# A fused attention and feed-forward kernel on one core: its first two iterations and the preparation of its weights arranged anew

### What is the reference?

```python
def attention(x, Wq, Wk, Wv, Wp, bp, rel_table):        # x 8 x 1024 x 256, 16 heads of 64
    bias = rel_table[clip(s - t + 16, 0, 32)]           # one value per head and distance
    q, k, v = (einsum('btc,hcd->bhtd', x, W) for W in (Wq, Wk, Wv))
    scores = where(causal, einsum('bhtd,bhsd->bhts', q, k) / 8 + bias, -inf)
    return heads_joined(softmax(scores) @ v) @ Wp + bp

def ffn(x, W_r, W_k, W_v, mu_r, mu_k):
    xr, xk = (mu * x + (1 - mu) * shifted_by_one(x) for mu in (mu_r, mu_k))
    return sigmoid(xr @ W_r.T) * (square(relu(xk @ W_k.T)) @ W_v.T)

x = x + layernorm(attention(layernorm(x), ...))
x = x + layernorm(ffn(layernorm(x), ...))
```

### What does the change do?

It touches what runs before iteration 8, the masking constant, and the bookkeeping of the PSUM banks; the order of the later iterations and of the closing stage stays. The three weight matrices are loaded apart, those of queries and keys ahead of x, and that of values later. The largest values go over the partitions by a transpose, a row maximum and a matmul with ones in place of GpSimd's reduction. ScalarE norms the first tokens, scales the bands, and scales the weights in place before it copies the high part; GpSimd subtracts the low part of all weights but the first pairs' of queries and keys, which VectorE makes. The projections of the first two pairs and the first pair's row maxima are written out in an order of their own and use six PSUM banks. The largest values of the later weights are found in iteration 1 together and their splits stand in iterations 3 to 5. Iterations 0 to 7 get an order of their own on every engine.

```diff
-MASKED = -3.0e38
+MASKED = -2.0 ** 100
...
-SCALES_READY, WP_SCALES_READY, FFN_SCALES_READY = 5, 11, 22
+QK_READY, V_READY, LATE_READY = 4, 8, 25
+LATE = 1
...
+EARLY_TASKS = [("o2", 1, "prev"), ("late", 0, "late"), ("o3", 0, "prev"), ("q0", 1, "qkv"), ("q1", 0, "qkv"),
+               ("o0", 1, "att"), ("v0", 0, "qkv"), ("k0", 1, "qkv"), ("v1", 1, "qkv"), ("o1", 0, "att"),
+               ("k1", 0, "qkv")]
...
+START = [("q0", -2, 2), ("k0", -2, 3), ("q1", -2, 4), ("k1", -2, 5), ("q0", -1, 0), ("q1", -1, 1), ("k0", -1, 0),
+         ("k1", -1, 1), ("v0", -2, 0), ("v1", -2, 1), ("v0", -1, 0), ("v1", -1, 1)]
+START_ORDER, QK_ORDER = ("q0", "k0", "q1", "k1"), ("q0", "q1", "k0", "k1")
...
+        ones, top_diag, top_row = y[0:6, 0:P], y[0:6, P:P + 6], y[0:6, P + 6:P + 7]
+        late_top, late_all = y[:, P + 8:P + 14], y[:, P + 14:P + 20]
...
+        banks = [misc[0][:], misc[1][:], score_ps[1][:, 0], score_ps[1][:, 1], score_ps[0][:, 0], score_ps[0][:, 1]]
+        top_ps = max_ps[:, 0]
+        head_ps = [misc[0][:], misc[1][:], max_ps[:, 1], score_ps[0][:, 1]]
...
+        fill_ps = [max_ps, score_ps[0], score_ps[1], max_ps, score_ps[0], score_ps[1], score_ps[0], score_ps[1], max_ps]
...
-            sp.dma_start(x0, x_rows[0:NB].rearrange("g p c -> p g c")).then_inc(x0_in, 16)
-            sp.dma_start(w_f32, wqkv.rearrange("m (k p) n -> p m k n", p=P)).then_inc(weights_in, 16)
-            load_head(NB)
+            def load_weights(i):
+                sp.dma_start(w_f32[:, i], wqkv[i].rearrange("(k p) n -> p k n", p=P)).then_inc(weights_in[i], 16)
+            load_weights(0)
+            load_weights(1)
+            for half in range(2):
+                rows = slice(half * HALF, (half + 1) * HALF)
+                sp.dma_start(x0[:, rows], x_rows[rows].rearrange("g p c -> p g c")).then_inc(x0_in[half], 16)
...
+            load_weights(2)
+            load_head(NB)
+            held(band_out, 32)
...
+            for k in range(2):
+                sp.dma_start(wp_f32[k], wp[k * H * D // 2:(k + 1) * H * D // 2].rearrange("(k p) n -> p k n", p=P)
+                             ).then_inc(wp_in, 16)
...
+            def turn_tops(case, src, scratch):
+                count = src.shape[1]
+                pe.wait_ge(top_ready, case + 1)
+                pe.transpose(scratch[0:count, 0:P], src, ident[:]).then_inc(top_spread, 1)
+            def spread_tops(case, count, scratch):
+                pe.wait_ge(top_spread, 4 * case + 3)
+                pe.matmul(scratch[:, P:P + count], ones[0:count, :], top_diag[0:count, 0:count], start=True,
+                          stop=True).then_inc(top_spread, 1)
...
+            def first_fill(f):
+                if f == 0:
+                    pe.wait_ge(ones_ready, 3)
+                    pe.wait_ge(band_scaled, 1)
+                    pe.wait_ge(proj_hi, 4)
+                elif f < 3:
+                    pe.wait_ge(proj_lo, 4)
+                elif f < 6:
+                    pe.wait_ge(fill_used, f - 2)
+                elif f == 8:
+                    pe.wait_ge(vec_setup, V_READY - 3)
+                else:
+                    pe.wait_ge(fill_used, f - 1)
+                fill_tile(fill_ps[f], f, -1)
...
+            turn_tops(0, top[:, 0:2], top_ps)
+            spread_tops(0, 2, top_ps)
+            for g in range(5):
                 transpose_heads(g)
+            project_qk("q0", -2, 0, 0)
+            transpose_heads(5)
+            transpose_heads(6)
+            project_qk("k0", -2, 0, 0)
+            transpose_heads(7)
+            project_qk("q1", -2, 0, 0)
+            project_qk("k1", -2, 0, 0)
             pe.wait_ge(cleared, 6)
-            for span in ALL_SPANS:
-                def body(m, par, at, span=span, has=span.has):
...
+            first_fill(0)
+            first_fill(1)
+            first_fill(2)
+            project_qk("q0", -1, P, 0)
+            first_fill(3)
+            transpose_maxima(0, -1)
+            first_fill(4)
+            project_qk("q1", -1, P, 0)
+            first_fill(5)
+            pe.wait_ge(shift_ready[0], 1)
+            turn_tops(1, top[:, 2:3], top_ps)
+            first_fill(6)
+            spread_tops(1, 1, top_ps)
+            project_qk("k0", -1, P, 0)
+            first_fill(7)
+            project_qk("k1", -1, P, 0)
+            first_fill(8)
+            score(-1, 1, 1, 0, -1)
+            transpose_maxima(1, -1)
+            project_v("v0", -2, 0, 0, 0)
+            project_v("v1", -2, 2, 0, 0)
+            project_v("v0", -1, 4, 0, 0)
+            project_v("v1", -1, 6, 0, 0)
...
+            def early(n):
+                m, par, at, has = n // 2, n % 2, n % NPAIR, parts_of(n)
+                pair = (at + LEAD) % NPAIR
+                ring = (n + LEAD) // NPAIR % 2 * T
+                if has["prev"]:
+                    weigh_values(2, m, par, 1)
+                if has["next"]:
+                    fill(m, par, 0, at)
+                if has["att"]:
+                    score(m, par, 0, 1, at)
+                if n == LATE:
+                    late_turn(n)
+                    late_spread(n)
+                if has["prev"]:
+                    weigh_values(3, m, par, 1)
+                if has["qkv"]:
+                    project_qk("q0", n, pair * P, ring)
+                if has["att"]:
+                    score(m, par, 0, 2, at)
+                    score(m, par, 0, 3, at)
+                if has["next"]:
+                    fill(m, par, 1, at)
+                if has["qkv"]:
+                    project_qk("q1", n, pair * P, ring)
+                if has["next"]:
+                    fill(m, par, 2, at)
+                if has["att"]:
+                    score(m, par, 0, 4, at)
+                    score(m, par, 0, 5, at)
+                if has["next"]:
+                    fill(m, par, 3, at)
+                if has["att"]:
+                    weigh_values(0, m, par, 0)
+                if has["qkv"]:
+                    project_v("v0", n, 4 * par, pair // 2 * 2 * P, ring)
+                if has["next"]:
+                    transpose_maxima(0, n)
+                if has["att"]:
+                    score(m, par, 0, 6, at)
+                if has["next"]:
+                    fill(m, par, 4, at)
+                if has["qkv"]:
+                    project_qk("k0", n, pair * P, ring)
+                if has["next"]:
+                    fill(m, par, 5, at)
...
+                if has["qkv"]:
+                    project_qk("k1", n, pair * P, ring)
+                if has["att"]:
+                    score(m, par, 0, 11, at)
+                if has["next"]:
+                    transpose_maxima(1, n)
+                    score(m, par, 1, 0, at)
+...
+            def first_norm(g):
+                act.wait_ge(x0_root, 12 * (g // HALF + 1))
+                act.wait_ge(x0_in[g // HALF], 16)
+                nc.scalar.activation(x0[:, g, :], x0[:, g, :], ACT.Identity, bias=bias0[:, g:g + 1],
+                                     scale=r0[:, g:g + 1]).then_inc(x0_ready, 1)
+            def split_high(i):
+                act.wait_ge(vec_setup, QK_READY)
+                act.wait_ge(weights_in[i], 16)
+                nc.scalar.activation(w_split[:, 0, i, :, 0:FIRST], w_f32[:, i, :, 0:FIRST], ACT.Copy,
                                      scale=w_scale[:, i:i + 1]).then_inc(split_hi, 1)
-            def split_wp_high():
-                act.wait_ge(vec_setup, WP_SCALES_READY)
...
+            def split_values():
+                act.wait_ge(vec_setup, V_READY)
+                act.wait_ge(weights_in[2], 16)
+                nc.scalar.activation(w_f32[:, 2], w_f32[:, 2], ACT.Copy, scale=w_scale[:, 2:3]).then_inc(rest_scaled, 1)
+                act.wait_ge(rest_scaled, 2)
+                nc.scalar.copy(w_split[:, 0, 2, :, 0:FIRST], w_f32[:, 2, :, 0:FIRST]).then_inc(split_hi, 1)
+            def split_rest(i):
+                rest = w_f32[:, i, :, FIRST:H * D]
+                if i == 1:
+                    nc.scalar.activation(rest, rest, ACT.Copy, scale=w_scale[:, 1:2]).then_inc(rest_scaled, 1)
+                    act.wait_ge(rest_scaled, 1)
+                elif i == 0:
+                    act.wait_ge(q_scaled, 1)
+                nc.scalar.copy(w_split[:, 0, i, :, FIRST:H * D], rest).then_inc(split_hi, 1)
+            def scale_band(pairs):
+                act.wait_ge(vec_setup, QK_READY)
+                act.wait_ge(band_in, 16 * 8)
+                nc.scalar.activation(band_bf[:, pairs], band[:, pairs], ACT.Copy, scale=band_unit[:]).then_inc(band_scaled, 1)
+            def scale_bandT(heads):
+                act.wait_ge(vec_setup, QK_READY)
+                act.wait_ge(bandT_in, 16 * 4)
+                nc.scalar.activation(bandT[:, heads], bandT[:, heads], ACT.Copy, scale=band_unit[:]).then_inc(band_scaled, 1)
...
+            split_high(0)
+            split_high(1)
+            first_norm(0)
+            first_norm(1)
+            first_norm(2)
+            first_norm(3)
```

(258 more changed lines are left out.)

1328 lines of the change are left out of this document (751 added, 577 removed).

### Where does the old version spend its time?

How to read it: one execution, slowest core, us unless ns; L and a number is a source line. 1 busy time by engine, 2 the same in 40 slices (tenths; PEclk the granted TensorE clock), 3 DMA queues, 4 the chain that set the end, 5 groups by cost and what they waited for, 6 DMA issues and landing times. The chain is left out here.

```text
span 2204.5 us, 76383 instructions
## 1 busy us (share of the span) xinstructions
PE 2068.1 (94%) x29904; PEld 1390.0 (63%) x29904; DVE 1947.6 (88%) x5227; ACT 1757.1 (80%) x2644; POOL 1798.8 (82%) x1485
## 2 busy tenths in 40 slices
PE   2797999999999999999999999999999999999976
PEld 1354566666666666666667666666666666666655
DVE  8786878999999999999999999999999998898857
ACT  2577888888888888888888888888888888888844
POOL 4367767889898998898889889988888898888862
PEclk8898999999999999999999999999999999999988
DMA  7111212233223222322322333222322322221251
GB/s 177 35 45 30 50 36 71 60 74 79 62 60 68 70 65 72 79 72 53 74 62 67 69 79 76 58 64 62 73 67 75 79 55 58 56 66 55 67 125 41
DMA packets 337606, 147.99 MB, mean 67 GB/s; under 512 B 173024, under 2 KB 336480, under 8 KB 337248
## 3 DMA queue, kind: packets, MB, share of 16 engines
q1 hardware_dynamic: 337248, 143.11, 26.6%
HBM read 25.04 MB, written 43.06 MB: 31 GB/s over the span
## 5 line engine op out<-in xcount | busy, mean ns | idle before, releaser
L1837 POOL TENSOR_TENSOR probs<-probs_f,probs 128x1024 f16<-128x1024 f32 (+3 forms) x704 | 1116.4, 1601 | 185.5 <-ACT probs L1040 178.1
L1020 ACT ACTIVATE probs_f<-score_ps,score_unit 128x1024 f32<-128x1024 f32 (+3 forms) x704 | 619.9, 881 | 278.9 <-DVE score_ps L1361 125.3
L1343 DVE TENSOR_REDUCE row_max<-max_ps 128x2 f32<-128x1024 f32 (+2 forms) x640 | 629.6, 1001 | 11.0 <-PE max_ps L719 10.9
L1040 ACT CAST probs<-probs_f 128x1024 f16<-128x1024 f32 (+3 forms) x704 | 573.3, 814 | 18.4
L753 PE MATMUL misc<-v_pair,probs 128*128 128x65 f16 x4608 | 440.4, 194 | 1.7 <-issue 1.7
L754 PE MATMUL misc<-v_pair,probs 128*128 128x64 f16 x4608 | 439.2, 193 | 0.0
L755 PE MATMUL misc<-v_pair,probs 128*128 128x65 f16 x4608 | 438.4, 193 | 0.0
L753 PEld LDWEIGHTS misc<-v_pair,probs 128*128 128x128 f16 x4608 | 418.0, 97 | 28.0 <-issue 22.2
L754 PEld LDWEIGHTS misc<-v_pair,probs 128*128 128x128 f16 x4608 | 419.2, 98 | 0.9
L755 PEld LDWEIGHTS misc<-v_pair,probs 128*128 128x128 f16 x4608 | 419.2, 98 | 0.0
L640 PE MATMUL misc<-xT,w_split 128*128 128x512 f16 x1536 | 368.2, 383 | 21.0 <-DVE q_lo L1302 17.1
(11 more groups left out here) (201 smaller groups left out, 3827.3 us busy)
## 6 DMA issues: line engine op xcount, KB each, us to landing
v_pair<-v_calc SPq DMA_DIRECT2D x64, 516.0 KB, 3.9
o_scratch<-o_stage SPq DMA_DIRECT2D x128, 256.0 KB, 3.2
xh<-x SPq DMA_DIRECT2D x56, 128.0 KB, 3.2
x_res<-x SPq DMA_DIRECT2D x56, 128.0 KB, 2.6
out<-tail SPq DMA_DIRECT2D x56, 128.0 KB, 1.7
shift_all<-shift_row SPq DMA_DIRECT2D x256, 1.0 KB
probs<-wqkv SPq DMA_DIRECT2D x1, 3072.0 KB, 12.8
probs<-band_scratch SPq DMA_DIRECT2D x8, 144.0 KB, 6.4
```

Of the source, the lines that this page charges most:

```text
L1020: nc.scalar.activation(dst, score_ps[t % 2][:, :, 0:width], ACT.Exp, scale=score_unit[:]).then_inc(exp_done, 1)
L1040: nc.scalar.copy(dst, src).then_inc(hi_done, 1)
L1343: last = dve.tensor_reduce(dst[:, :, i % 4:i % 4 + 1], max_ps[:, :, col:col + width], AX.X, ALU.max)
L1837: pool.tensor_tensor(low, copy_of(par + ahead, t)[:, 0:2 * width], high, ALU.subtract).then_inc(lo_done_pool, 1)
```

### How fast was the old version?

| what | before |
|---|---|
| median of 3, us | 2209.36 |
| profiled execution: its own time, us | 2206.79 |
| profiled execution: span, us | 2204.5 |
| granted TensorE clock, mean | 0.98 |
| PE busy, us (share) | 2068.1 (94%) |
| DVE busy, us (share) | 1947.6 (88%) |
| POOL busy, us (share) | 1798.8 (82%) |
| ACT busy, us (share) | 1757.1 (80%) |

### What was predicted before the run?

The prediction took TensorE to bound the steady part, which the change leaves alone, and expected gains ahead of it: 18 + 14 + 5 = 37 us, so 2172 us, with 2150 to 2192 us as the range.

### Did it help?

The kernel now needs 2.3% less time.

The changed kernel takes 2158.29 us (median of four, 2156.9 to 2160.96) against 2209.54 us: a ratio of 0.9769, 95% interval 0.9752 to 0.9786, or 51 us less. The profiled execution took 2158.2 us, its span is 2156.4 us, and the mean granted clock is 0.989.

The account below looks back on a forecast made before the run.

Parts of the forecast that it names:

- 18 us in the preparation ahead of the first scores: Before iteration 0: TensorE's 17.12 us wait for q_lo goes, plus 4 us for fills, less 3 us: 18 us gained.
- 14 us in the first three iterations: From 82 to 188 us: one late weight step, split by GpSimd, gets back 14 of 18.4 us of TensorE idling.
- 5 us from a new order in the five after: Iterations like that of 247 to 276 us idle 2.7 us; new order may save 1 us in each of five.
- some 8 us sooner: Preparation: the weights' maximum comes some 8 us sooner, but the normalised x later, so this gains little.
- 4 us were expected: Preparation: fills spread over three tiles gain 4 us.
- the 3 us given back: Preparation: ScalarE's scaling of bands and rest of weights, and the values' four projections ahead of iteration 0, cost 3 us.
- The prediction's way to a slower kernel: Waits of about 10 us in seven of eight early iterations: 70 us lost against 37 gained, near 2242 us; slower 0.04.

### Why the predicted time was near, and which of its reasons failed

The forecast was 2172 us (2150 to 2192) from a sum of 37 us: 18 us in the preparation ahead of the first scores, 14 us in the first three iterations, 5 us from a new order in the five after. Measured were 2158.29 us and 51 us: 21.8, 13.9 and 16.1 us by the starts of the iterations, with 0.7 us lost in the four after them. The main causes that runs show are three: the new order of iterations 3 to 7, beyond the two iterations that the title names (16.4 us slower with the old order put back there alone), GpSimd's reduction over partitions inside an iteration (11.6 us slower with it put back alone), and GpSimd's scaling of the bias bands beside VectorE (9.5 us faster with it moved to ScalarE in the kernel before, alone). These are 37.5 us; the other 13 to 14 us, most of them in the preparation, no run took apart. That the time fell inside the range is partly luck: one term was a third of what came, and the two that came near had another cause.

**The order was mis-sized.** The prediction gave it 1 us in each of five iterations. It gives 3.2 us each, 16.1 us in all. The prediction looked at TensorE's 2.7 us of idle time per iteration and assumed that most of it would stay. With the old order put back in iterations 3 to 7, two neighbouring ones with the same work took 29.3 us at a granted clock of 1.00 and 30.6 us at 0.94; with the new order iterations 5 to 7 take 27.6 us each, with TensorE busy 27.27 us of the last one at a clock of 1.00. So the waits nearly all went, and with them, where the clock fell, about 1.3 us of slow matmuls that a table of idle time doesn't show. In the old lists only a tile of row maxima stands between the last two scores in iterations 3 to 7; from iteration 8 on the output projection stands there too. That this gap is the reason is read from the traces and not shown by a run: with one output product moved into it, and the new order of transfers with it, the kernel took 2185.5 us, slower still, because a transfer came late. Which piece of the order carries the 16 us stays open.

**The first iterations: right size, wrong cause.** The prediction laid their idle time to the splits of late weights on VectorE and ScalarE, and expected 14 us; 13.9 us came. But 11.9 us of these are iteration 2, and that was GpSimd's reduction over partitions; that the two sizes agree is luck. The reduction's record shows 0.39 us, yet GpSimd does nothing for 6.21 us ahead of it and 7.36 us behind it; the probabilities, whose low parts GpSimd makes, wait, and TensorE with them for 8.21 us. With a copy in the reduction's place, and every split kept, the old kernel took 2199.09 us, 9.8 us less, and the iteration 30.6 us in place of 42.4. The Trainium skill, GPSIMD Engine Reference, section "Instruction dispatch", tells of about 6 us for the first call of a freshly loaded kernel, with no visible instruction. The 6.21 us here, and 5.80 us in the changed kernel with the reduction put back, agree with it in size; it was the reduction's third run in the old kernel, though, and what fills these 6 us, or the 7.2 to 7.4 us behind, no run shows.

**The preparation: the wait was named, not its cause.** TensorE waited 17.12 us for the low part of the first queries, which stood behind 19.54 us of VectorE's work on low parts of weights (three instructions). The prediction had the wait go because that work leaves VectorE. The wait did go. But with two of the three instructions given back to VectorE the changed kernel took 2157.04 us, no more than without, as they now last 1.8 us each. In the kernel before, two of the three lasted 8.9 us because GpSimd was scaling the bands; with the bands on ScalarE there, and all three still on VectorE, they lasted 5.28 us together, and the wait was 3.00 us. What counted was taking GpSimd's large instructions from beside them. The Trainium skill, SBUF — State Buffer, section "Terms", says that VectorE and GpSimd arbitrate for a pair of SBUF ports that one of them holds for a full instruction, and that the loser is blocked. The trace agrees: 8.96 us for an instruction beside one of GpSimd's of 8.83 us, 1.8 us for the same alone.

**Small terms.** The prediction had the largest values of the weights on every partition some 8 us sooner, and little gained by it. They come 12.6 us sooner (12.95 against 25.59 us), and the first projection starts 8.4 us sooner. The stretch of the first row maxima, which now go through three tiles, is 5.2 us shorter, where 4 us were expected. In place of the 3 us given back, 11.4 us went between these maxima and the first exponential of iteration 0: the values' projections stand there, and VectorE waits 4.08 us for a transfer of x. No run tried these three one by one. The prediction's way to a slower kernel, new waits of 10 us in each early iteration, did not come.

### What carries over to other kernels?

Ask of a long record whether the instruction is long or was held up: compare it with one of the same shape elsewhere in the trace, and look at what the other engine did meanwhile. Look at idle time on both sides of a custom operation of GpSimd before trusting its recorded duration, and take such an operation out of a loop in which other engines wait for GpSimd. Where iterations at the start lack part of the steady work, try an order of their own for their lists: here it was worth 3.2 us an iteration, more than the idle time of TensorE alone.

### What did the hardware show that was not expected?

- GpSimd's reduction over partitions (0.39 us recorded) kept the engine for 13.4 to 14.0 us, 5.8 to 6.2 us of it ahead and 7.2 to 7.4 us behind, inside an iteration of the old kernel and put back into the changed one. Another reduction of the old kernel, at 71.74 us in the preparation, had 5.96 us of idle time ahead of it too, but GpSimd then waited for VectorE, and nothing that the trace shows was held up by it.
- VectorE's 128x1536 scale-and-subtract took 1.8 us with GpSimd idle and 8.9 us beside GpSimd's 128x2304 scaling, and both engines' records counted the time as busy. How long GpSimd's scaling takes alone no run shows.
- With the old order in iterations 3 to 7 put back, TensorE's waits of 1.31, 0.16 and 0.94 us between the last scores of one iteration were followed by a granted clock of 0.51 and 0.64 in the two stretches of 2 us from 304 us on; in the iteration before, with the same lists, the clock stayed at 1.00.
